# A sparse cross-attention block: copies of the value parts moved to VectorE, weighing by halves, and a reordered end

## The edit

Three things are changed. In the loop, VectorE instead of ScalarE copies the value parts: one copy stands behind the four masks, the other behind the ordering and ahead of the last eviction; TensorE's check of the thresholds (`marks`) comes first in its stage, and exponentials stand between a value product and the adding of its parts. GpSimd's weighing (`after_first`, `after_second`) runs by halves of a group. The drain and the expert layers are written out in a new order, with the transposed exponentials in two PSUM banks instead of three once the loop has ended, two banks for the last product, and the deviations of both layer norms from powers on GpSimd instead of roots on ScalarE.

```diff
@@ VectorE, the copy and the loop @@
+            def copy_parts(g, h):
+
+                n = g * 2 + h
+                dve.wait_ge(s_av, n + 1)
+                if n >= 2:
+                    dve.wait_ge(s_cb, n - 1)
+                dve.tensor_copy(parts[h][:], ps_parts).then_inc(s_pt, 1)
...
+                evict(s, 0)
+                if s >= 3:
                     mask(s - 3, 2)
                     mask(s - 3, 3)
...
+                if s >= 4:
+                    copy_parts(s - 4, 1)
+                if s >= 2:
                     candidates(2)
...
+                if s >= 2:
                     order(s - 2)
+                if s >= 3:
+                    copy_parts(s - 3, 0)
+                evict(s, 3)
@@ TensorE, the loop @@
+            for s in range(NG):
+                if s >= 3:
+                    marks(s - 3)
+                if s >= 4:
                     values_of(s - 4, 1)
+                if s >= 3:
+                    exps(s - 3, 0, 3)
+                if s >= 4:
                     add_parts(s - 4, 1)
@@ GpSimd @@
-            def after_first(g):
+            def after_first(g, h):
+
+                c, k = col(g * G + h * QT, QT), col(h * QT, QT)
+                pool.tensor_scalar(f_off[:, k], sgn[0][:, c], -1.0, AIMED, ALU.mult, ALU.add)
+                pool.drain()
+                weigh(f_off[:, k], k, STIFF0)
...
+            def deviation(b, n, eps, done):
+
+                var, dev, new, half = (a[:, b:b + n, :] for a in (eag_all[:, :, :, 1], estd_all, enew_all, c_half))
+                pool.tensor_scalar(var, var, eps, None, ALU.add)
+                pool.drain()
+                pool.tensor_tensor(dev, var, half, ALU.pow)
+                pool.drain()
+                pool.tensor_tensor(new, dev, dev, ALU.mult)
+                pool.drain()
+                pool.tensor_tensor(new, new, var, ALU.mult)
+                pool.drain()
+                pool.tensor_scalar(new, new, -0.5, 1.5, ALU.mult, ALU.add)
+                pool.drain()
+                pool.tensor_tensor(dev, dev, new, ALU.mult).then_inc(done, 1)
@@ ScalarE, last stage of counts @@
+            counts(g, 2, 1)
+            exps(g - 2, 6, 9)
+            for b in range(B - 1):
+                normed_T(b)
+            counts(g, 3, 0)
@@ VectorE, after the last eviction @@
+            select(g, 0)
+            for b in range(B - 1):
+                choose(b)
+            candidates(0)
+            fetch(g - 1)
+            select(g, 1)
+            verify(g - 1)
+            for k in range(G):
+                mask(g - 1, k)
+            dve.drain()
+            tokens(0, 0)
@@ TensorE, the drain @@
+            marks(g - 1)
+            mask(0, 0)
+            values_of(g - 2, 1)
+            bias(0)
+            add_parts(g - 2, 1)
+            up_pair(0, 0)
+            exps(g - 1, 0, 3)
+            up_pair(0, 1)
+            exps(g - 1, 3, 6)
+            up_pair(0, 2)
+            exps(g - 1, 6, 9)
+            values_of(g - 1, 0)
+            exps(g - 1, 9, 12)
+            add_parts(g - 1, 0)
+            exps(g - 1, 12, 14)
+            up_pair(0, 3)
+            values_of(g - 1, 1)
+            mask(1, 0)
+            add_parts(g - 1, 1)
+
+            marks(g)
+            bias(1)
+            up_pair(1, 0)
+            exps(g, 0, 9)
...
```

More of the change, by code:

```diff
@@ L195, in build @@
         xb = each(T)
[L196 to L199, removed]
+        ecnT, x1, xn2, xnT2 = (each(T, 3) for _ in range(4))
+        picks = carve(NE * P)[0:NE, :]
+        picks_b = carve(NE * P // 2, BF16)[0:NE, :]
+        rz, emx = each(QT * H), each(QT)
+        est, elog, eone = (tiles(each(QT * n)) for n in (6, NE, NE))
+        eag_all = carve(B * QT * 2).rearrange("p (b t s) -> p b t s", b=B, t=QT)
+        estd_all, enew_all, c_half = (carve(B * QT).rearrange("p (b t) -> p b t", b=B) for _ in range(3))
+        eag = [eag_all[:, b, :, :] for b in range(B)]
+        estd = [estd_all[:, b, :] for b in range(B)]
         assert used[0] <= 3 * G * NK
         carve_from(0)
-        for a in (ecn, ecnT, x1, xn2, xnT2):
+        for a in (ecnT, x1, xn2, xnT2):
             a += each(T, 1)
+        ecn = x1
+        xm = each(2 * T, 2)
         wfs = carve(NI // P * D).rearrange("p (c d) -> p c d", c=NI // P)
-        b1s = carve(NI)
         hT = [carve(NI * QT).rearrange("p (c q) -> p c q", c=NI // P) for _ in range(2)]
@@ L212, in build @@
         assert used[0] <= 2 * G * NK
-        assert NE + (NE + 2) // 3 < KC and NI == 4 * P and B == 4 and 3 * P <= (B - 1) * H * VD
+        assert NE + (NE + 2) // 3 <= KC - 2 and NI == 4 * P and B == 4 and 3 * P <= (B - 1) * H * VD
         def w1_at(e, c):
@@ L218, in w1_at, with b1_at @@
                     V_all[:, NE + e // 3, e % 3 * P:e % 3 * P + P])
+        def b1_at(c):
+            return V_all[0:NE, KC - 2, c * P:c * P + P] if c < 3 else V_all[0:NE, KC - 1, 0:P]
         kfree = kst_flat[:].bitcast(F32)
[L222 to L226, removed]
+        oneT = [kfree[0:NE, b * T:b * T + T] for b in range(B)]
+        used_b = 2 * B * T
         oneT_b = [kst_flat[0:NE, used_b + b * T:used_b + b * T + T] for b in range(B)]
@@ L325, in build, with bank_x, emptied @@
         ps_heads = ps[:, 7, L:L + QT * VD]
+        XL = 2 * XN * (NG - 1)
+        def bank_x(x):
+            return 4 + (x % XB if x < XL else x % (XB - 1))
+        def emptied(x):
+            return max([v + 1 for v in range(max(0, x - 2 * XB), x) if bank_x(v) == bank_x(x)], default=0)
         def ps_x(x):
-            return ps[:, 4 + x % XB, :]
+            return ps[:, bank_x(x), :]
         def ps_bad(g):
             return ps_x(g * 2 * XN)[0:1, 0:G + 1]
-        CHAIN = [0, 1, 2, 6]
-        UP = [0, 4, 0, 4]
+        CHAIN = [0, 1, 2, 4]
+        UP = [0, 2, 0, 2]
         def ps_chain(b):
@@ L468, in _, with first_layer @@
-            for s in range(NG + 4):
-                on = stages(s)
-                if on[5]:
+            def first_layer():
+                sp.wait_ge(s_av, NT // QT // B * (B - 1))
+                sp.dma_start(V_all[:, 0:NE, 0:3 * P], W1[:, :, 0:3 * P].rearrange("e d n -> d e n")).then_inc(s_ew, 16)
+                for e in range(0, NE, 3):
+                    n = min(3, NE - e)
+                    sp.dma_start(V_all[:, NE + e // 3, 0:n * P].rearrange("p (e n) -> p e n", e=n),
+                                 W1[e:e + n, :, 3 * P:].rearrange("e d n -> d e n")).then_inc(s_ew, 16)
+                sp.dma_start(V_all[0:NE, KC - 2, 0:3 * P], b1[:, 0:3 * P]).then_inc(s_ew, 16)
+                sp.dma_start(V_all[0:NE, KC - 1, 0:P], b1[:, 3 * P:]).then_inc(s_ew, 16)
@@ new lines, in _ @@
+            for b in range(B):
+                sp.dma_start(xb[b].rearrange("p (n d) -> p n d", n=QT),
+                             x[b * T:b * T + T, :].rearrange("(n p) d -> p n d", p=P)).then_inc(s_ex, 16)
+            sp.dma_start(picks, picks_in).then_inc(s_epk, 16)
+            highest(NG - 1)
+            sp.wait_ge(s_msk, G * (NG - 1))
+            sp.dma_start(wfs, Wf.rearrange("(c p) d -> p c d", p=P)).then_inc(s_wf, 16)
+            sp.wait_ge(s_msk, G * NG)
+            for dst, src in ((bfb, bf), (gab, gamma), (beb, beta)):
+                sp.dma_start(dst, src.rearrange("(a d) -> a d", a=1).broadcast_to([P, D])).then_inc(s_late, 16)
@@ L606, in judge, with shifted @@
                 pool.tensor_tensor(bad[:], early[:], tied[:], ALU.add).then_inc(s_badr, 1)
[L609 to L638, removed]
+            def deviation(b, n, eps, done):
[11 more added lines that the diff above has]
+                pool.tensor_tensor(dev, dev, new, ALU.mult).then_inc(done, 1)
+            def shifted(h):
                 for dst, src, vec in ((xnb, xn2, bfb), (x1b, x1, beb)):
@@ L642, in _ @@
                                        vec.unsqueeze(1).broadcast_to([P, QT, D]), ALU.add).then_inc(s_ads, 1)
+            pool.wait_ge(s_st0, B)
+            for s in range(1, NG):
+                g = s - 1
+                first_step(g, 0)
+                after_first(g, 0)
+                first_step(g, 1)
+                after_first(g, 1)
+                second_step(g, 0)
+                after_second(g, 0)
+                second_step(g, 1)
+                after_second(g, 1)
+                third_step(g, 0)
+                third_step(g, 1)
+                highest(g)
+                if g >= 1:
+                    judge(g - 1)
+            g = NG - 1
+            first_step(g, 0)
+            after_first(g, 0)
+            first_step(g, 1)
+            after_first(g, 1)
+            second_step(g, 0)
+            after_second(g, 0)
+            second_step(g, 1)
+            after_second(g, 1)
+            pool.wait_ge(s_ex, 16 * B)
+            pool.memset(c_half, -0.5)
+            for h in range(B):
+                pool.tensor_tensor(xb[h].rearrange("p (n d) -> p n d", n=QT),
+                                   xb[h].rearrange("p (n d) -> p n d", n=QT),
```

(352 more changed lines are left out.)

168 lines of the change are left out of this document (39 added, 129 removed).

## The program it belongs to

```python
# 4 batches, 256 queries, 1601 keys, width 128, 16 heads of 8; 8 experts of 512
x = x + _L0_xattn_ref(_layernorm(x), ctx, ctx, Wq, bq, Wk, bk, Wv, bv, Wo, bo)
x = x + _L0_ffn_ref(_layernorm(x), Wr, W1, b1, Wo, bo, gamma, beta)
# attention: scores / sqrt(8); per row only the 800 largest of 1601 go into the softmax
topk_scores, topk_idx = jax.lax.top_k(scores, topk)
sm = jax.nn.softmax(topk_scores, axis=-1)
# feed-forward: one expert per token, the argmax of the router
for e in range(E):
    mask = (expert_idx == e)[:, None].astype(x.dtype)
    inter = inter + mask * jax.nn.gelu(x @ W1[e] + b1[e], approximate=False)
y = inter @ Wo + bo + x
out = (y - mean(y)) * rsqrt(var(y) + 1e-12) * gamma + beta
```

## The kernel as it stood

| | |
|---|---|
| median of 3 runs | 1371.95 us (1371.55 to 1375.23) |
| profiled execution | 1375.08 us, span 1373.3 us |
| TensorE busy | 944.6 us (69%) |
| VectorE busy | 1135.4 us (83%) |
| ScalarE busy | 1110.0 us (81%) |
| GpSimd busy | 737.3 us (54%) |
| DMA | 27 GB/s mean |

### Its profile

The page is one execution under the profiler, slowest core; times in us unless marked ns, Lnnn a source line. Parts: engine busy times, 40 slices in busy tenths (PEclk is TensorE's granted clock), DMA queues, the critical chain, the costliest instruction groups (busy, mean ns, idle before and its releaser), DMA issues. The chain is left out here.

```text
span 1373.3 us, 21954 instructions
## 1 busy us (share of the span) xinstructions
PE 944.6 (69%) x6024; PEld 563.4 (41%) x6024; DVE 1135.4 (83%) x3247; ACT 1110.0 (81%) x1676; POOL 737.3 (54%) x2074
## 2 busy tenths in 40 slices
PE   5852266677777777777777777646677777668996
PEld 4630133333443444333334333323333333446675
DVE  2756989999999999999999999799999999945132
ACT  1328899999999999999999999949999999951321
POOL 3005756666666666666666666665666666620100
PEclk9965555655555555555555555556655666658698
DMA  4630111111111111111111111101111113110000
GB/s 131 219 126 9 16 17 17 17 17 17 17 17 17 17 18 17 17 17 17 17 17 17 17 17 16 17 9 18 17 17 17 17 17 70 17 10 1 7 4 12
DMA packets 74137, 37.43 MB, mean 27 GB/s; under 512 B 44660, under 2 KB 67320, under 8 KB 73992
## 3 DMA queue, kind: packets, MB, share of 16 engines
q1 hardware_dynamic: 73992, 35.84, 13.7%
HBM read 27.95 MB, written 7.87 MB: 26 GB/s over the span
## 5 line engine op out<-in xcount | busy, mean ns | idle before, releaser
L680 ACT ACTIVATE signs<-arena,trial 128x1601 int8<-128x1601 f32 x512 | 830.1, 1631 | 41.5 <-POOL trial L586 30.0
L912 PE MATMUL ps<-qst,kst 74*128 74x256 bf16 (+1 forms) x832 | 305.6, 377 | 196.7 <-DVE drop L1479 124.0
L915 PE MATMUL ps<-ident_b,drop 128*128 128x128 bf16 (+1 forms) x1664 | 310.0, 289 | 0.0
L1272 DVE MAX8 cand<-y 128x8 f32<-128x228 f32 (+1 forms) x896 | 279.8, 383 | 10.1
L1452 DVE TENSOR_SCALAR_CACHE_REDUCE arena<-ps,shift 128x1601 f32<-128x1601 f32 x128 | 240.0, 1875 | 20.3 <-PE ps L962 13.7
L691 ACT ACTIVATE arena<-ps 128x512 f32<-128x512 f32 (+1 forms) x448 | 221.0, 562 | 41.2 <-PE ps L915 40.9
L962 PE MATMUL ps<-kst,qst 72*128 72x512 bf16 (+1 forms) x512 | 192.1, 528 | 88.4 <-DVE arena L1452 85.0
L531 POOL TENSOR_SCALAR trial<-sgn,nunit,base 128x1 f32<-128x1 f32 x128 | 89.8, 712 | 302.6 <-ACT signs L680 302.6
L1266 DVE SCALAR_TENSOR_TENSOR y<-arena,trial 128x1601 f32<-128x1601 f32 x128 | 240.9, 1882 | 7.3 <-ACT signs L680 5.1
L915 PEld LDWEIGHTS ps<-ident_b,drop 128*128 128x128 bf16 (+1 forms) x1664 | 225.1, 135 | 40.5
L930 PE MATMUL ps<-arena,V_all 128*9 128x256 f32 (+1 forms) x1664 | 215.1, 608 | 33.8 <-ACT heads_q L706 33.1
(11 more groups left out here) (187 smaller groups left out, 1153.6 us busy)
## 6 DMA issues: line engine op xcount, KB each, us to landing
kst<-k_parts SPq DMA_DIRECT2D x192, 75.0 KB
k_parts<-arena SPq DMA_DIRECT2D x12, 400.2 KB, 4.2
arena<-in_ctxT SPq DMA_DIRECT2D x4, 800.5 KB
arena<-in_ctx SPq DMA_DIRECT2D x4, 768.0 KB
qst<-q_parts SPq DMA_DIRECT2D x192, 12.0 KB
q_parts<-arena SPq DMA_DIRECT2D x36, 64.0 KB, 1.6
qst<-tops SPq DMA_DIRECT2D x128, 0.5 KB
V_all<-in_W SPq DMA_DIRECT2D x1, 1536.0 KB
```

Source lines behind the costliest of these rows:

```text
L680: act.activation(signs[:, k, :], S_at(g, k), ACT.Sign, bias=trial[:, col(t)], scale=-1.0, accum_out=sgn[r % 2][:, col(t)]).then_inc(s_cnt[ ...
L912: pe.matmul(ps_x(x)[0:m, q:q + L], kst[0:3 * PART + 2, n % HR, c * P:c * P + m], qst[0:3 * PART + 2, n % HR, :], start=True, stop=False)
L915: mm = pe.matmul(ps_x(x)[0:m, q + t * P:q + t * P + P], drop[h * QT + t][:, c * P:c * P + m], ident_b[:], start=False, stop=(t == QT - 1))
L1272: dve.max(cand[:, k, 8 * i:8 * i + 8], y[k % 2][:, i * SEG:e])
```

## Expected

The prediction took ScalarE and VectorE together to bound the loop, and TensorE in program order the end. Its terms, -1 - 10 + 6 = -5 us, gave 1367 us, 8 times in 10 between 1350 and 1383.

## On the chip

Run time went up by 3.7%.

| | before | after |
|---|---|---|
| median | 1373.24 us of 4 runs (1371.55 to 1375.23) | 1423.35 us of 4 runs (1421.56 to 1428.65) |
| ratio | | 1.0371, 95% interval 1.0338 to 1.0404: slower |
| span of the profiled execution | 1373.3 us | 1420.5 us |
| first to last eviction | 1075.1 us | 1144.6 us |
| last eviction to the end | 205.4 us | 186.2 us |

The loop became 69.5 us longer and the end 19.2 us shorter. The last three rows are differences of the starts of VectorE's evictions in the timelines.

A forecast was written before the change was run, and what follows sets the result against it.

The forecast's parts named there:

- The step that failed: Loop, weighing on GpSimd: halves cost GpSimd a few instructions and it has room; no time was set against them.
- VectorE's share of the loop: Loop: with the copies taken over, VectorE lands at about 34.2 to 34.5 us a stage; over 29 stages -1 us.
- The price of a copy: Loop, VectorE: a copy priced like its 0.42 us addition from PSUM; two need 0.84 us per stage.
- Taking work off ScalarE: Loop: without its two copies of 0.39 us per stage, ScalarE could run a stage in about 33.2 instead of 34.4 us.
- The warning that VectorE's copy would wait for TensorE's value product: Loop, ahead of the last eviction: 0.3 us in each of 29 stages, no end gain, 1381 us; slower had chance 0.32.
- a gain of 10 us: End: expert work fills TensorE's 3.58 us wait for the last masks and alternating banks remove shorter waits; 10 us.
- later counts and masks: End: last counts behind the normed batches' transposes, second-to-last masks behind the choice of experts; 6 us against the gain.
- The sum: Whole kernel: -1 us for the loop, -10 and +6 us for the end, together -5 us, giving 1367 us.

## Looking back

### Why the prediction was wrong

The change was forecast to give a slight gain, 1367 us within 1350 to 1383; the kernel takes 1423.35 us, 3.7% more than before.

**The main cause is the weighing by halves on GpSimd.** With it alone put back to whole groups, the changed kernel took 1355.67 us, 1.2% less than before. With it alone added to the kernel before, that took 1420.83 us instead of 1371.36 us. GpSimd went from an engine with room to the one that sets the loop: 36.78 us per stage instead of 34.14 us.

**The step that failed** is the sentence that halves cost GpSimd a few instructions and that it had room: the forecast put their cost to the loop at nothing. There was room: GpSimd waited two times 3.4 us per stage for ScalarE's counts. It had two claims on it, and neither was priced.

- The instructions. A weighing by a half took 2.1 to 2.3 us from its first start to the next step's start where nothing held it up, a whole one 2.44 us: half the columns took almost the full time. A whole weighing from its first instruction to the next step's (before), then a half (after):

```profile
762.96 0.20 POOL L566 TENSOR_TENSOR goal<-trial,unit 128x4 f32<-128x4 f32 x1
763.12 0.20 POOL L517 TENSOR_TENSOR i_off<-f_at 128x4 f32<-128x4 f32 x1
763.48 0.24 POOL L519 TENSOR_SCALAR i_off<-i_off 128x4 f32<-128x4 f32 x1 [0.16 <-issue]
763.86 1.03 POOL L521 TENSOR_TENSOR i_off<-i_off,c_neg 128x4 f32<-128x4 f32 x1
765.03 0.20 POOL L523 TENSOR_TENSOR w_off<-f_at,i_off 128x4 f32<-128x4 f32 x1
765.40 0.19 POOL L573 TENSOR_SCALAR f_off<-sgn 128x2 f32<-128x2 f32 x1 [0.17 <-issue]
```

```profile
766.46 0.19 POOL L579 TENSOR_TENSOR goal<-trial,unit 128x2 f32<-128x2 f32 x1
766.61 0.19 POOL L528 TENSOR_TENSOR i_off<-f_at 128x2 f32<-128x2 f32 x1
766.97 0.23 POOL L530 TENSOR_SCALAR i_off<-i_off 128x2 f32<-128x2 f32 x1 [0.16 <-issue]
767.35 0.71 POOL L532 TENSOR_TENSOR i_off<-i_off,c_neg 128x2 f32<-128x2 f32 x1
768.20 0.20 POOL L534 TENSOR_TENSOR w_off<-f_at,i_off 128x2 f32<-128x2 f32 x1
768.56 0.19 POOL L562 TENSOR_SCALAR f_at<-sgn 128x2 f32<-128x2 f32 x1 [0.16 <-issue]
```

Only the power (`i_off<-i_off,c_neg`) is shorter on two columns. Four halves instead of two wholes are about 4 x 2.2 - 2 x 2.44 = 3.9 us per stage.
- Standing still beside VectorE. A GpSimd instruction that comes up during one of VectorE's selections, which take two inputs from SBUF (the scores, twice) for 1.88 us, ends with it: 1.81 us for one that takes 0.25 us elsewhere. The same holds beside the two pairs of masks. Before, two of the four selections began while GpSimd waited for counts and cost it nothing. With the waits used up, GpSimd meets all of them. In one stage of each trace, the time above that of the same instructions elsewhere adds up to 9.1 us in the changed kernel (1.6 + 1.6 + 3.0 + 0.7 + 0.6 + 1.6) and 5.3 us in the one before (1.6 + 1.5 + 0.2 + 0.6 + 1.4). Averaged over the 16 stages from group 6 on, it is 9.1 and 5.3 us too.

These fit the stage: 3.9 us of instructions and 3.8 us more of standing still, less 5.1 us of waiting that was given up (6.8 us to 1.75 us), make 2.6 us; the stage grew by 2.64 us. That the standing still is real, and decides, is shown by the changed kernel with a selection that read its scores once, and with as many GpSimd instructions. It took 1339.09 us, or some 1358 us by an estimate that adds the exact search, which it leaves out. GpSimd's busy time fell from 934.6 to 736.5 us, 6.2 us for each of 32 groups, and the stage from 36.78 to 34.42 us, although VectorE's selection still took 1.875 us. Without the standing still, the added instructions fit into the room.

The Trainium skill has this rule: SBUF — State Buffer, section "Who interferes with whom", says that GpSimd's one SBUF port pair is VectorE's second, that a VectorE instruction with two SBUF inputs contends with a GpSimd instruction that reads SBUF, that one in a two-port mode contends too, and that whoever comes second is blocked for the whole instruction. The trace agrees: 1.81 us beside a selection with two inputs, 0.20 to 0.26 us beside one with one input. Whether the masks run in such a mode, no run here shows. The same section says that a `tensor_scalar` that also writes out its accumulator does not enter the two-port modes; the selection of that run is of this form, at 1.875 us, and GpSimd ran on beside it.

**VectorE's share of the loop was right.** It was put at 34.2 to 34.5 us per stage with the copies, more than ScalarE's 33.2 us. With whole weighing and the copies on VectorE, a stage took 34.36 us and VectorE led the chain of work that ended last (50%, and 13% for its queue). The price of a copy, 0.42 us, was right too. Taking work off ScalarE gave nothing: with whole weighing, the kernel took 1355.67 us with the copies on VectorE and 1354.61 us with them on ScalarE. The warning that VectorE's copy would wait for TensorE's value product came true in the changed kernel, 7.7 us in three stages, and did not decide: with the copies back on ScalarE and the halves kept, the kernel still took 1406.63 us.

**What stays open** is why the copies on VectorE cost 17 us of the loop while halves are there (1144.6 against 1127.1 us), and nothing without. The traces show where the time goes: in the 16 stages from group 6 on, GpSimd's instructions beside selections and masks took 9.1 us per stage more than the same ones elsewhere with the copies on VectorE, and 8.4 us more with them on ScalarE. GpSimd's waits for counts were 0.2 us per stage shorter with the copies on VectorE, and the rest of its time was the same. That leaves the 0.5 us by which the stage differs. So GpSimd stands still longer; why it does, no run isolated.

**The end was under-estimated.** It was given a gain of 10 us less 6 us for later counts and masks. It became 20.8 us shorter with whole weighing, 205.4 to 184.6 us. TensorE from the last eviction to the end (stretch, us, busy of TensorE, its weight loads, VectorE, ScalarE, GpSimd, granted clock, DMA share, GB/s), in the kernel before and in the changed kernel with whole weighing:

```profile
1169.80:1373.30 203.50, 159.28 (x927) 118.41 (x927) 90.89 (x293) 78.64 (x145) 36.00 (x94) 0.74 0.05 9
```

```profile
1171.20:1353.90 182.70, 145.70 (x914) 108.89 (x914) 88.99 (x285) 66.15 (x130) 47.44 (x129) 0.82 0.06 10
```

Idle time fell by 7.2 us (44.2 to 37.0 us), between the 4 us net and the 10 us that were counted on. The other 13.6 us are busy time: much the same TensorE work, at a mean granted clock of 0.82 instead of 0.74 of the higher of its two levels (2.4 GHz; 0.5 would be the lower one, 1.2 GHz). The same instructions took less time, as those that recompute scores transposed and the value products show (out<-in, count, busy, mean ns of one, idle before; the kernel before, then the changed kernel with whole weighing):

```profile
L912 PE MATMUL ps<-qst,kst 74*128 74x256 bf16 x74 | 26.0, 364 | 11.4 <-DVE drop L1479 11.4
L930 PE MATMUL ps<-arena,V_all 128*9 128x256 f32 x168 | 15.9, 534 | 4.7 <-ACT heads_q L706 4.7
```

```profile
L964 PE MATMUL ps<-qst,kst 74*128 74x256 bf16 x72 | 20.9, 315 | 7.6 <-DVE drop L1579 5.5 <-ACT arena L741 2.0
L982 PE MATMUL ps<-arena,V_all 128*9 128x256 f32 x168 | 14.2, 486 | 2.5 <-ACT arena L741 2.5
```

The sum had priced TensorE's work at unchanged durations, and left the clock out.

### What to carry to other kernels

Before work is added to GpSimd, look at what VectorE does at that time: beside an instruction with two inputs in SBUF, GpSimd can stand still to its end, so its free time is not the span less its busy time, and its idle time can be what hides these collisions. Splitting a chain of small GpSimd instructions by columns nearly doubled its cost here, 2.2 us for a half against 2.4 us for the whole, so shortening one wait this way has to be paid on the whole chain. A busy share does not name the bound: here the engine at 66% set the loop, while those at 81% and 77% waited, and the chain that ended last and the waits showed it.

### What the runs showed of the hardware

- Single GpSimd instructions of about 0.25 us lasted 1.8 us beside a VectorE instruction with two SBUF inputs, and a pair of about 0.66 us lasted 3.6 us where it met a selection and two masks; the selection itself stayed at 1.88 us.
- These are recorded durations. The Trainium skill, Perfetto Trace Analysis, section "GPSIMD Engine Instruction", advises to time GpSimd by the spacing of starts instead. Here both agree: the instruction at 743.37 us lasted 1.81 us by the record, and the next one started 1.78 us after it.
- The TensorE work of the end ran at a mean granted clock of 0.82 in the new order, with 37.0 us of idle time, and at 0.74 in the old one, with 44.2 us. Which part of the order raised it was not tried.
